# Graph aggregation: 17 sorted superblocks for 18, and sums in three parts of 32 columns

### Which function is being tuned?

```python
h = jnp.maximum(layernorm(x, axis=-1), 0.0)          # x: 12500 x 16
m = (h[src] @ W_node.T + edge_attr @ W_review.T) * edge_w   # edge_attr: 400000 x 64
out = x + jax.ops.segment_sum(m, dst, num_segments=12500)   # dst is sorted
```

### Which lines change?

One superblock moves from the sorted to the gathered ones (18 to 17, 7 to 8), so the loop makes 16 turns. The p groups grow from 175 to 200: eight in the first phase, twelve in each turn, with six buffers for five. Sums are cut into parts of 32 columns, three for each tile, and lie on partitions 0 to 95 without a gap. `rel_s`, hits, `perm` and `place_h` handle all groups of a step with one instruction. The last two additions of a turn go in between the four subtractions of `split_ranks`. `base_row` moves into a free row of `acc`.

```diff
-GATHERED = 7
-SORTED = 18
+GATHERED = 8
+SORTED = 17
-RP = 5
-P_STEPS = [2, 4, 5, 7, 8, 10, 11, 13, 14, 15]
-FIRST_STEPS = [11, 12, 13, 14, 15]
+RP = 6
+P_STEPS = [2, 3, 4, 6, 7, 8, 9, 10, 12, 13, 14, 15]
+FIRST_STEPS = [8, 9, 10, 11, 12, 13, 14, 15]
...
+def slots_of(x):
+    first = SUMS[x][0] % RS
+    assert first + len(SUMS[x]) <= RS
+    return slice(first, first + len(SUMS[x]))
...
-                def hits_s(u, g):
-                    dve.wait_ge(rel_s_in, ps * NSG + u * GROUPS + g + 1)
-                    find_hits(hit_s[:, g % RS], rel_s[:, g % RS]).then_inc(hit_s_in, 1)
+                def hits_s(u, x):
+                    n = len(SUMS[x])
+                    if n:
+                        dve.wait_ge(rel_s_in, ps * (SORTED * SORTED_STEPS) + u * SORTED_STEPS + x)
+                        find_hits(hit_s[:, slots_of(x)].rearrange("p s j w -> p (s j) w"), rel_s[:, slots_of(x)].rearrange("p s j i -> p (s j) i"), n * J
+                                  ).then_inc(hit_s_in, 1)
...
-                    for g in groups_unsorted(0):
-                        make_perm(t + 1, g)
+                    make_perm(t + 1, 1)
+
+                    split_ranks(u, 0)
+                    split_ranks(u, 1)
                     add_of_s(STEPS - 1, 0)
+                    split_ranks(u, 2)
                     add_of_s(STEPS - 1, 1)
-                    split_ranks(u)
+                    split_ranks(u, 3)
...
+                parts_p = ((0, 32), (32, 64), (64, 80))
+                parts_s = ((0, 32), (32, 64), (64, 96))
...
-                        for low, high in ((0, CUT), (CUT, F)):
-                            last = nc.tensor.matmul(seg_p(x)[row_of(low):row_of(high - 1) + 1, :], vals_p[:, slot, j, low:high], sel_p[:, slot, j, :],
+                        for low, high in parts_p:
+                            last = nc.tensor.matmul(seg_p(x)[low:high, :], vals_p[:, slot, j, low:high], sel_p[:, slot, j, :],
                                                     start=(j == 0), stop=(j == J - 1))
...
-                        for low, high in ((0, CUT), (CUT, FS)):
-                            last = nc.tensor.matmul(seg_s(g)[row_of(low):row_of(high - 1) + 1, :], vals_s[:, g % RS, j, low:high], sel_s[:, g % RS, j, :],
+                        for low, high in parts_s:
+                            last = nc.tensor.matmul(seg_s(g)[low:high, :], vals_s[:, g % RS, j, low:high], sel_s[:, g % RS, j, :],
                                                     start=(j == 0), stop=(j == J - 1))
```

More of the change, by code:

```diff
@@ L98, in step_of @@
     return [y for y in range(STEPS) if g in SUMS[y]][0]
+SORTED_STEPS = sum(bool(s) for s in SUMS)
+def slots_of(x):
+    first = SUMS[x][0] % RS
+    assert first + len(SUMS[x]) <= RS
+    return slice(first, first + len(SUMS[x]))
 def place_p(x):
@@ L162, in sem @@
             return ctx.enter_context(nc.semaphore(name))
-        acc = sb("acc", [row_of(FS), N + WINDOW])
-        base_row = sb("base_row", [1, NG], I32)
+        acc_raw = sb("acc", [P, N + WINDOW])
+        acc = acc_raw[0:FS, :]
+        base_row = acc_raw[FS:FS + 1, 0:NG].bitcast(I32)
         rel_t = sb("rel_t", [P, TILES])
@@ L242, in bass_gnn_preln @@
         ones = sb("ones", [P, P])
-        w_rows = sb("w_rows", [H, row_of(FS)])
-        w_cols = sb("w_cols", [row_of(FS), BLOCK])
+        w_rows = sb("w_rows", [H, FS])
+        w_cols = sb("w_cols", [FS, BLOCK])
         span = sb("span", [C, 3, J])
@@ L359, in seg_p @@
         def seg_p(x):
-            return seg[x % 2][0:row_of(F), 0:WINDOW]
+            return seg[x % 2][0:F, 0:WINDOW]
         def seg_s(g):
@@ L364, in seg_s @@
             n = 1 + g - SUMS[x][0]
-            return seg[x % 2][0:row_of(FS), n * WINDOW:(n + 1) * WINDOW]
+            return seg[x % 2][0:FS, n * WINDOW:(n + 1) * WINDOW]
         def edge_of(g):
@@ L395, in _ @@
             sp.dma_start(wgt_f, edge_weight.rearrange("(c e) o -> c (e o)", c=C)).then_inc(wgt_in, 16)
+            sp.dma_start(w_rows[:, 0:R], w_review).then_inc(w_in, 16)
+            sp.dma_start(w_rows[:, R:F], w_node).then_inc(w_in, 16)
+            sp.dma_start(w_rows[:, F:FS], w_node).then_inc(w_in, 16)
             sp.wait_ge(zeros_made, 1)
[L397 to L400, removed]
             for i in range(2):
@@ L511, in _ @@
             pool.wait_ge(ident_zero, 2)
-            nc.gpsimd.affine_select(out=h_only[:], in_=h_only[:], compare_op=ALU.is_ge, fill=0.0, base=-row_of(R),
+            nc.gpsimd.affine_select(out=h_only[:], in_=h_only[:], compare_op=ALU.is_ge, fill=0.0, base=-R,
                                     pattern=[[0, 1]], channel_multiplier=1)
@@ L530, in _ @@
             nc.gpsimd.memset(turn_i[:], 0).then_inc(made, 1)
-            nc.gpsimd.memset(acc[:], 0.0).then_inc(acc_step, 1)
+            nc.gpsimd.memset(acc, 0.0).then_inc(acc_step, 1)
             pool.wait_ge(h_stored, 16)
@@ L581, in _ @@
             act.wait_ge(turned, FIRST_W + 1)
-            nc.scalar.copy(w_cols[:, 0:H], turn_bank[FIRST_W % 4][0:row_of(FS), 0:H]).then_inc(placed, 1)
+            nc.scalar.copy(w_cols[:, 0:H], turn_bank[FIRST_W % 4][0:FS, 0:H]).then_inc(placed, 1)
             for i, (k, m) in enumerate(rank_parts):
@@ L618, in rel_of_p, with rel_of_s @@
                     nc.scalar.copy(rel_p[:, slot], rel_t[:, bass.ds(q * J, J)].unsqueeze(2).to_broadcast([P, J, 2])).then_inc(rel_p_in, 1)
-                def rel_of_s(u, g):
-                    nc.scalar.copy(rel_s[:, g % RS], rel_t[:, bass.ds(u * LISTS + (QT + g * J), J)].unsqueeze(2).to_broadcast([P, J, 2])
-                                   ).then_inc(rel_s_in, 1)
+                def rel_of_s(u, x):
+                    n = len(SUMS[x])
+                    if n:
+                        rows = rel_t[:, bass.ds(u * LISTS + (QT + SUMS[x][0] * J), n * J)].rearrange("p (s j) -> p s j", j=J)
+                        nc.scalar.copy(rel_s[:, slots_of(x)], rows.unsqueeze(3).to_broadcast([P, n, J, 2])).then_inc(rel_s_in, 1)
                 def sel_of_p(q, slot):
@@ L628, in sel_of_s, with place_h @@
                 def sel_of_s(u, g):
-                    act.wait_ge(hit_s_in, ps * NSG + u * GROUPS + g + 1)
+                    act.wait_ge(hit_s_in, ps * (SORTED * SORTED_STEPS) + u * SORTED_STEPS + step_of(g))
                     weigh(sel_s[:, g % RS], hit_s[:, g % RS], u * LISTS + (QT + g * J)).then_inc(sel_s_in, 1)
[L632 to L635, removed]
+                def place_h(u, x):
+                    n = len(SUMS[x])
+                    if n:
+                        act.wait_ge(unsorted, ps * NSG + u * GROUPS + SUMS[x][-1] + 1)
+                        nc.scalar.copy(vals_s[:, slots_of(x), :, R:FS],
+                                       edge_h[(x + 1) % 2][:, 0:n * HP].rearrange("p (s q f) -> p s q f", q=J, f=2 * H)).then_inc(h_placed, 1)
                 def round_ranks(u):
@@ L647, in _ @@
                     if step + 3 >= STEPS:
-                        for g in SUMS[step + 3 - STEPS]:
-                            rel_of_s(0, g)
+                        rel_of_s(0, step + 3 - STEPS)
                     if step + 2 in FIRST_STEPS:
@@ L656, in _ @@
                         if step > 1:
-                            for g in SUMS[step]:
-                                place_h(t, g)
+                            place_h(t, step)
                         for x in ([2, 3] if step == 0 else [step + 3]):
@@ L662, in _ @@
                                 rel_of_p(t * PER_STEPS + q, slot_of(q))
-                        for g in SUMS[(step + 3) % STEPS]:
-                            rel_of_s(t if step + 3 < STEPS else t + 1, g)
+                        rel_of_s(t if step + 3 < STEPS else t + 1, (step + 3) % STEPS)
                         if step == 0:
@@ L667, in _ @@
                                 sel_of_s(t, g)
-                            for g in SUMS[1]:
-                                place_h(t, g)
+                            place_h(t, 1)
                         if step + 2 in P_STEPS:
@@ L681, in _ @@
                             sel_of_s(SORTED - 1, g)
-                    for g in groups_unsorted(step):
-                        place_h(SORTED - 1, g)
+                    if step + 1 < STEPS:
+                        place_h(SORTED - 1, step + 1)
                     if step + 3 < STEPS:
-                        for g in SUMS[step + 3]:
-                            rel_of_s(SORTED - 1, g)
+                        rel_of_s(SORTED - 1, step + 3)
                     if step + 2 < STEPS:
@@ L704, in _ @@
             dve.sem_inc(pass_open, 1)
-            for i in range(2):
-                nc.vector.memset(seg[i][:], 0.0).then_inc(seg_zero, 1)
             dve.wait_ge(x_in, 16)
@@ L743, in _ @@
             assert here is key_a
-            dve.wait_ge(w_in, 64)
-            nc.vector.tensor_scalar(w_rows[:, row_of(R):], w_rows[:, row_of(R):], 1.0 / SCALE, None, ALU.mult).then_inc(w_scaled, 1)
+            dve.wait_ge(w_in, 48)
```

(72 more changed lines are left out.)

8 lines of the change are left out of this document (1 added, 7 removed).

### What does the profiler show before the change?

How to read it: one execution, slowest core, us unless ns; L and a number is a source line. 1 busy time by engine, 2 the same in 40 slices (tenths; PEclk the granted TensorE clock), 3 DMA queues, 4 the chain that set the end, 5 groups by cost and what they waited for, 6 DMA issues and landing times.

```text
span 1768.5 us, 93668 instructions
## 1 busy us (share of the span) xinstructions
PE 1501.2 (85%) x33622; PEld 1453.0 (82%) x33622; DVE 1465.0 (83%) x3663; ACT 984.1 (56%) x4304; POOL 899.9 (51%) x931
## 2 busy tenths in 40 slices
PE   0116998989898989898989898989898989898965
PEld 0116898989898989897989898989898989898953
DVE  7997887888888888888878887878887888787875
ACT  1111375656565656565656565656565656565654
POOL 3250465555555556565656565656565656464300
PEclk9657999989999999899989899989998999998976
DMA  3404355445454545454545454545454545454554
GB/s 116 85 4 103 87 125 125 114 115 137 117 128 113 132 111 133 112 129 115 126 115 125 119 126 115 129 111 130 120 132 107 134 117 132 110 132 115 124 103 53
DMA packets 507265, 202.36 MB, mean 114 GB/s; under 512 B 470303, under 2 KB 487428, under 8 KB 506492
## 3 DMA queue, kind: packets, MB, share of 16 engines
q1 hardware_dynamic: 475877, 186.76, 41.7%
q0 software_dynamic: 28000, 7.22, 4.7%
q10 hardware_dynamic: 2865, 1.61, 0.5%
HBM read 192.50 MB, written 2.99 MB: 111 GB/s over the span
## 4 chain that ended last, share of the span: by engine, by line
PE 45%; DVE 27%; issue 14%; DVEq 11%; DMA 1%; ACT 1%; SPq 0%; ACTq 0%
PE found L1135 31%; PE seg L1169 7%; DVEq L899 6%; DVE big L794 4%; PE seg L1159 4%; DVE found L850 3%; DVE perm L884 3%; DVE found L856 3%; DVEq L891 2%; DVE mid L869 2%; PE edge_h L1149 2%; DVE acc L903 1%; DVE found L861 1%; DVE by_rank L912 1%; DVE by_rank L738 1%
## 5 line engine op out<-in xcount | busy, mean ns | idle before, releaser
L552 POOL DMA_INDIRECT vals_p<-h_ext,idx_t x875 | 881.0, 1007 | 700.7 <-PE seg L1159 461.5
L1135 PE MATMUL found<-table,big 128*128 128x128 f16 (+4 forms) x18432 | 992.0, 217 | 69.6 <-DVE by_rank L912 39.9
L1135 PEld LDWEIGHTS found<-table,big 128*128 128x128 f16 x18432 | 948.7, 101 | 94.7 <-DVE by_rank L912 45.0
L614 ACT ACTIVATE mid<-mid,wgt_t 128x64 f32<-128x64 f16 x2250 | 563.4, 333 | 163.6 <-DVE mid L869 163.4
L794 DVE TENSOR_SCALAR big<-low_all,own 128x2004 f16<-128x2004 f16 x580 | 411.5, 751 | 4.8 <-DMA low_all<-low_dram 3.5
L614 ACT ACTIVATE sel_p<-hit_p,wgt_t 128x64 f32<-128x64 f16 x875 | 227.8, 335 | 282.8 <-DVE hit_p L869 278.7
L1169 PE MATMUL seg<-mid 128*47 128x64 f32 (+1 forms) x9000 | 311.1, 224 | 17.8 <-DVE acc L903 12.0
L1169 PEld LDWEIGHTS seg<-mid 128*47 128x47 f32 (+1 forms) x9000 | 279.7, 127 | 21.8 <-DVE acc L903 10.1
L903 DVE SCALAR_TENSOR_TENSOR acc<-seg,count_s,acc 113x64 f32 x450 | 127.6, 284 | 194.6 <-issue 114.9
L884 DVE TENSOR_TENSOR perm<-edge_no,pos_t 128x640 f16<-128x640 f16 x450 | 204.2, 486 | 0.0
L850 DVE COPY_PREDICATED found<-bits,found 125x512 f32<-125x512 uint8 (+1 forms) x270 | 157.3, 583 | 10.8 <-PE found L1135 10.8
(11 more groups left out here) (135 smaller groups left out, 595.4 us busy)
## 6 DMA issues: line engine op xcount, KB each, us to landing
low_all<-low_dram SPq DMA_DIRECT2D x144, 501.0 KB
mid<-in_edge_attr_dram SPq DMA_DIRECT2D x450, 160.0 KB
vals_p<-in_edge_attr_dram SPq DMA_DIRECT2D x180, 160.0 KB
vals_p<-h_ext,idx_t POOLq DMA_INDIRECT x875
big<-in_dst_dram SPq DMA_DIRECT2D x1, 1562.5 KB
big<-in_edge_weight_dram SPq DMA_DIRECT2D x1, 1562.5 KB
h_ext<-mid SPq DMA_DIRECT2D x2, 781.2 KB
big<-in_src_dram SPq DMA_DIRECT2D x1, 1125.0 KB
```

What stands on the lines that cost most here:

```text
L552: pool.indirect_dma_start(vals_p[:, slot_of(q), j, R:F], None, h_ext, bass.IndirectOffsetOnAxis(ap=idx_t[:, q * J + j:q * J + j + 1], axis=0),
L614: last = nc.scalar.activation(sel[:, j, :], hit[:, j, :], ACT.Copy, scale=wgt_t[:, bass.ds(tile + j, 1)])
L1135: last = nc.tensor.matmul(found[x % 2][:, r * P:r * P + n], hot[:, x // 2 % 2, a, col:col + P], rows, start=(a == 0 and part == 0), stop=( ...
```

### How long did it take before?

| what | value |
|---|---|
| time, median of 3 | 1770.35 us (1764.68 to 1770.6) |
| profiled execution: time, span | 1770.21 us, 1768.5 us |
| busy: TensorE, VectorE, ScalarE, GpSimd | 85%, 83%, 56%, 51% |
| chain that ended last, by engine | PE 45%, DVE 27%, issue 14%, DVEq 11% |
| look-up matmuls (L1135) | 18432, 992.0 us busy |
| sum matmuls, s (L1169) and p (L1159) | 9000, 311.1 us and 3500, 132.7 us |
| `perm` (L884) and hits (L869) of one group, on VectorE | 486 ns and 317 ns each |
| addition of one s group (L903) | 284 ns each |
| `split_ranks` (L912), 4 per sorted superblock | 72, first start 212.3 us, last 1695.4 us |
| gathers (L552) | 875, 1007 ns each |

### What was expected?

TensorE was taken to bound the loop, busy 81.7 of a turn's 87.3 us, with VectorE close behind. The terms summed as 1770 - 87 + 24 + 3 - 16 - 4 = 1690 us, range 1668 to 1722.

### Did it help?

Change in run time: -2.3%.

The kernel takes 1725.99 us after the change (median of 8 runs, 1720.44 to 1730.44), against 1767.99 us before: a ratio of 0.9765, with a 95% interval from 0.9748 to 0.9781. It is faster by 42 us, where 80 us were forecast (1770 to 1690).

The account below looks back on a forecast made before the run.

Parts of the forecast that it names:

- The lost turn: Main loop: one turn of seventeen disappears, 87 us less, the largest term.
- the p groups that move elsewhere: Loop and first phase: two more per turn cost 1.5 us, 24 us in all; three more in first phase, 3 us.
- 4 us of sort: Prologue, mostly VectorE's sort: 17/18 of the keys are sorted, about 4 us less.
- the three parts should be neutral: Sums on TensorE: 32-column parts run side by side, so six instructions last as long as four; no change in time.
- with two subtractions ahead of the additions the look-ups should follow the transposes directly: End of a turn: look-ups no longer wait behind additions and subtractions; 1 us less per turn, 16 us.
- The strongest rival that the prediction named: Sums on TensorE: three parts overlap no more than two, 10 us more per turn, about 1855 us; slower overall given 0.07.

### Why was the prediction wrong?

The direction was right and most of the large terms held, but the time lay outside the range: 1726 us for 1690. The kernel became faster because of the turn that it no longer makes, 80 us; three parts gave back 21 us of that, and one instruction for two groups together with the new order at the turn's end 16.5 us. What was forecast and didn't come lies in these two: the turn's end, where 16 us of gain were taken off, is the larger miss, and the three parts, taken as neutral, the other.

The lost turn was sized well, and the p groups that move elsewhere too dear. With the parts of before and the other changes kept, going from 18 sorted superblocks to 17 took the kernel from 1785.0 to 1704.6 us, 80 us less. The forecast's terms for it (a turn of 87 us gone, 27 us for the p groups, 4 us of sort) sum to 64 us less. It took 1.5 us per turn for two more p groups; a turn grew by 0.5 us in these two kernels (88.02 to 88.53 us), 1.1 us more in the steady part and 0.6 us less at the turn's end, which makes the 16 us.

**The step that failed first: "the three parts should be neutral".** As matmuls they are: a p group takes 0.75 us in 30 instructions, in two parts 0.76 us in 20. But the forecast counted only the array's time, and six instructions for four are also to be fetched. With three parts TensorE stopped 43 times in the midst of runs of matmuls, for 24 us, waiting for no semaphore; each stop ended 1.2 to 1.7 us after a 16 KB packet of instructions landed, and the kernel before has no such stop. With the parts of 47 and the rest put back alone the kernel took 1704.6 us instead of 1726.0, and the stops in the steady part of a turn were gone; it then lasts 62.33 us for 63.80, shorter by about what the stops took. So three parts cost 21 us, by instructions that come late. With 18 superblocks they cost 38 us (1823.1 against 1785.0), and there the lost turn is worth 97 us (1823.1 to 1726.0): the shares of the parts of the change depend on the order in which they are taken. That the extra gathers are to blame is ruled out: with ten p groups a turn instead of twelve and three parts the stops grew to 68 us.

**The step that failed by more: "with two subtractions ahead of the additions the look-ups should follow the transposes directly".** 16 us were taken off for it. In the one turn that was read, the look-ups started at 909.41 us, right as the second subtraction ended, and that was read as the wait. It was chance. In every turn of the kernel before and of the changed one the look-ups start 0.40 to 0.45 us after TensorE's jump back to the head of its loop ends, whenever the subtractions ended, in the kernel before up to 1.8 us earlier. The compare and branch of that jump is recorded for 3.4 to 5.5 us. So the order couldn't help there, and it did harm on VectorE. Four subtractions in a row let VectorE's sequencer jump while they run; additions between them, which load a register first, put the jump behind them, and VectorE's idle time at the jump rose from 1.43 to 2.69 us on average. With the additions put back ahead of the subtractions it was 1.42 us, and the kernel took 1716.9 us instead of 1726.0, 9 us less. So the term missed by about 25 us: 16 that didn't come and 9 that were lost. One instruction for two groups and the new order together, without the other parts of the change, made the kernel before slower by 16.5 us (1785.0 us); about 9 of these are the order's, if it costs the same there. That the rest is due to the joined instructions wasn't tried by itself and stays open.

The Trainium skill ("Advanced Engine Details and Errata", Control Flow Timing) puts a compare-and-branch at about 108 ns. Where the loop ends, the trace has 0.08 us; it doesn't agree for the jump that closes a turn, 3.4 to 4.4 us on TensorE until the branch's record ends.

In sum: forecast 1690 us, and on top of it 21 us for the three parts and 33 us for the joined instructions and the order (16.5 us cost instead of 16 us gain), less 16 us by which the move of the superblock was worth more than its terms: 1728 us, against 1726 measured. That last term is luck; without it the forecast would have missed by over 50 us.

The strongest rival that the prediction named, three parts that don't overlap (1855 us), wasn't it: the parts overlap. It looked at the right instructions and at the wrong resource.

What stays open is what sets the place and size of the stops. They aren't a plain function of the number of instructions: with each sum as a single part, 3,070 matmuls and weight loads a turn, each turn had one stop of 2.8 us right behind the jump; with 3,730 there was none; and three parts with 18 superblocks, 4,430, had 4.0 us a turn where the changed kernel, 4,550, had 1.5 us. So it may be where the packets and the jump fall in the loop's code. Shifting the code against the packets wasn't tried.

### What carries over to other kernels?

In an unrolled loop with thousands of short matmuls look at the instructions as well as the columns: a split that costs the array nothing can leave TensorE without instructions (here 1.5 us a turn), and the sign is "issue" between weight loads of one and the same run. Before work is reordered at the seam of a loop, look at the sequencer's branch, and in every turn, not in one: if it ends after the wait that the profile names, the wait is not the limit, and an instruction that holds the sequencer up (a register load ahead of an addition) is best kept away from the loop's last instructions.

### What did the runs show of the hardware?

Two parts of 64 and 32 columns side by side took 128 ns per instruction of 64 moving columns, against 28 ns for parts of 47 and 33 and 18 ns for three parts of 32 (0.75 us less a tail of 0.22 us, by 30), and the kernel took 2767 us. The Trainium skill ("TensorEngine Tiling (Array Packing)", Key Properties) says that changing the tiling mode, not just the tile, drains TensorE; parts of more than 32 columns and of at most 32 would fall into different modes by its list ("Available Configurations"). The trace agrees with such a drain, but no run here shows it apart from other causes.

A single part of 96 columns took 1.88 us for two groups where three parts took 1.29 to 1.32 us. So splitting a float32 sum of 64 moving columns into parts of one kind does pay, and two parts (47 and the rest, 1.28 to 1.32 us) pay as much as three.
